# Attention stage: the fixed three weight sums per head become one, three or four, by head

**Profile.** How to read it: one execution, slowest core, us unless ns; L and a number is a source line. 1 busy time by engine, 2 the same in 40 slices (tenths; PEclk the granted TensorE clock), 3 DMA queues, 4 the chain that set the end, 5 groups by cost and what they waited for, 6 DMA issues and landing times. The chain is left out here.

```text
span 2346.2 us, 31772 instructions; the slowest of 8 cores (2323.6 to 2346.2 us)
## 1 busy us (share of the span) xinstructions
PE 1983.2 (85%) x11804; PEld 1095.8 (47%) x11804; DVE 1552.5 (66%) x1564; ACT 748.7 (32%) x875; POOL 220.8 (9%) x340
## 2 busy tenths in 40 slices
PE   1355266879797898999999999999999796999997
PEld 1343244768686743444444444444444342344443
DVE  6787577657575746776767676767888577545542
ACT  3443367546464511233333333332111353000000
POOL 0000000000000000011111011100110121111110
PEclk9677687989898999999999999999999899999998
DMA  8888988899999699988888888887775488645551
GB/s 222 279 285 268 227 225 194 203 222 209 205 213 205 159 330 337 319 286 287 293 290 295 295 295 290 287 288 259 264 263 181 163 281 275 245 188 193 208 212 47
DMA packets 94042, 573.98 MB, mean 245 GB/s; under 512 B 11202, under 2 KB 11458, under 8 KB 37186
## 3 DMA queue, kind: packets, MB, share of 16 engines
q1 hardware_dynamic: 46546, 327.61, 40.7%
q0 software_dynamic: 46192, 240.15, 37.8%
q10 hardware_dynamic: 1152, 4.19, 0.4%
HBM read 579.25 MB, written 48.23 MB: 267 GB/s over the span
## 5 line engine op out<-in xcount | busy, mean ns | idle before, releaser
L1354 PE MATMUL pu<-xnT 128*128 128x512 bf16 x2048 | 452.5, 379 | 0.0
L1354 PE MATMUL pg<-xnT 128*128 128x512 bf16 x2048 | 452.5, 379 | 0.0
L201 DVE TENSOR_REDUCE ppcol<-ppv 128x1 f32<-128x2048 f32 x116 | 263.0, 2280 | 79.7 <-DMA ppv<-wgu 79.7
L1354 PEld LDWEIGHTS pu<-xnT 128*128 128x128 bf16 x2048 | 200.5, 98 | 241.6
L1354 PEld LDWEIGHTS pg<-xnT 128*128 128x128 bf16 x2048 | 200.3, 98 | 241.2
L911 PE MATMUL pw<-xnT 128*128 128x256 bf16 x2048 | 258.6, 282 | 58.6 <-DMA xnT<-wo 31.3
L1561 PE MATMUL pd<-k,wdt 128*128 128x512 bf16 x1056 | 234.6, 384 | 17.3 <-DVE hq L1634 11.5
L1370 ACT ACTIVATE xnT<-hst 128x1024 f32<-128x1024 f32 x60 | 63.4, 1057 | 562.3 <-DVE hst L1445 562.3
L911 PEld LDWEIGHTS pw<-xnT 128*128 128x128 bf16 x2048 | 200.8, 101 | 88.7 <-issue 62.0
L1561 PEld LDWEIGHTS pd<-k,wdt 128*128 128x128 bf16 x1056 | 104.4, 99 | 145.6 <-issue 24.2
L1394 DVE TENSOR_SCALAR xnT<-wgu_i 128x2048 bf16<-128x2048 int32 x128 | 157.1, 1227 | 22.9 <-DVE wgu_i L1389 22.5
(11 more groups left out here) (228 smaller groups left out, 2367.1 us busy)
## 6 DMA issues: line engine op xcount, KB each, us to landing
ppv<-wgu SPq DMA_DIRECT2D x128, 1024.0 KB, 9.8
wguf<-wgu SPq DMA_DIRECT2D x128, 1024.0 KB, 7.9
wdf<-wd POOLq DMA_DIRECT2D x76, 1024.0 KB, 9.7
wdf<-wd SPq DMA_DIRECT2D x52, 1024.0 KB, 7.0
xnT<-wo POOLq DMA_DIRECT2D x32, 1024.0 KB, 12.3
h_spill<-hst POOLq DMA_DIRECT2D x60, 512.0 KB, 4.9
hq<-h_spill POOLq DMA_DIRECT2D x60, 512.0 KB, 5.7
xt<-x_tm POOLq DMA_DIRECT2D x16, 1024.0 KB, 8.6
```

Source lines behind the costliest of these rows:

```text
L201: v.reduce_sum(ppcol[:, n:n + 1], pp_v[n % NPV][:], axis=AX.X, apply_absolute_value=True).then_inc(s_ppv, 1)
L1354: mm = t.matmul(heads(bank[:, 512 * th:512 * (th + 1)], 4), wgu_t[k % NWT][:, 128 * c:128 * (c + 1)], k1r4[:, 4 * th:4 * (th + 1), c, :], ...
```

**Starting point.**

| what | value |
|---|---|
| measured time | 2336.08 us (2332.79 to 2336.58, 3 runs) |
| profiled execution | 2347.76 us; span of its slowest core (5) 2346.2 us |
| spans of the 8 cores | 2323.6 to 2346.2 us, granted clock 0.931 to 0.937 |
| PE, DVE, ACT, POOL busy | 85%, 66%, 32%, 9% |
| DVE sum of one tile (L201) | x116 in all, 2280 ns each |
| first and last start of the heads' first DVE instruction (L1094) | 388.1, 786.9 us |
| waits on Wo and on Wg, 400 to 880 us | PE pw L911 <- DMA xnT<-wo 31.3 us in 12; <-wgt 27.2 us in 9 |
| wait of the sums on their tile, 400 to 880 us | 36.2 us in 12, the longest 21.4 |
| the three sums of head 13 start at | 752.83, 759.53, 762.32 us |
| from issue to landing, a tile of w_gate_up for a sum | median 9.8 us over the whole program |

**Computes.**

```python
xn = layernorm(x)                                    # (4, 2048, 2048)
# attention, 16 heads of 128: compressed keys (softmax) + sliding window (tanh cap, softmax)
ao = c_out + sw_out                                  # per head
inter = einsum('btgf,gfi->btgi', ao, Wg)             # 4 groups of 4 heads, Wg (4, 512, 2048)
attn = inter.reshape(b, t, 4 * 2048) @ Wo            # Wo (8192, 2048)
# feed-forward with ternary weights
scale = clip(mean(abs(w)), 1e-5)                     # over ALL of w_gate_up (16384 x 2048), and of w_down
wq = clip(round(w / scale), -1, 1) * scale
ffn = bitlinear(silu(a) * b, w_down);  a, b = split(bitlinear(xn, w_gate_up))
out = x + attn + ffn
```

**Change tried.** The number of sums of a head now comes from a table: one in heads 4, 8 and 12, four in heads 1, 2, 5, 6, 9 and 10, three in the other seven; 48 in all, as before. `sum_slot` does those of one of the three places in the head. A head with one does it in the middle place (behind the eviction of the transposed output); a head with four does two there, one after the other, and one in each other place. Loads, buffers, and the order of the tiles are the same.

```diff
             tiles = list(range(PPV[2], PPV[3]))
+            sums_of = [1 if h in (4, 8, 12) else 4 if h % 4 in (1, 2) and h < 12 else 3
+                       for h in range(H)]
...
+            def sum_slot(h, slot):
+                for n in range({1: (0, 1, 0), 3: (1, 1, 1), 4: (1, 2, 1)}[sums_of[h]][slot]):
+                    pp_sum_v(v, tiles.pop(0))
...
                     scale_sw(h - 1, 2)
-                pp_sum_v(v, tiles.pop(0))
+                sum_slot(h, 0)
                 if h:
                     combine(h - 1)
                 evict_c(h)
                 if h:
                     evict_out(h - 1)
-                pp_sum_v(v, tiles.pop(0))
+                sum_slot(h, 1)
                 mask(h, 4, s_m4)
-                pp_sum_v(v, tiles.pop(0))
+                sum_slot(h, 2)
```

**After the run.** Run time stayed within half a per cent, up by 0.22%.

| | before | after |
|---|---|---|
| median of 15 interleaved runs | 2336.58 us | 2342.98 us |
| ratio of the runs, 95% interval | | 1.0022 (1.0011 to 1.0032) |

The changed kernel is 0.22% slower: 5.1 us (2.6 to 7.5). The ratio leaves out the executions of either kernel in which the cores of one die were held back, so it is smaller than the distance of the two medians.

A forecast was written before the change was run, and what follows sets the result against it. Attention stage bound by DMA in heads starting a group, by PE and VectorE about level in ordinary heads. Gain of 9 to 15 us against cost of 12 to 20 us: about 2 us slower, 2338 us, range 2325 to 2349.

The forecast's parts named there:

- 9 to 15 us of gain: Heads 4, 8 and 12: Wo unit lands about 3 us earlier, clock may hold; 3 to 5 us each.
- 12 to 20 us of cost: Six four-sum heads: longer PE waits for VectorE, plus the fourth sum's tile load, partly hidden behind waits for Wo.
- the 13.7 us of the cost: Six four-sum heads: PE waits about 2.3 us longer in each for VectorE, 13.7 us for six.
- Up to 1.7 us more per head from a clock that holds: Fetching heads: with a shorter wait for the Wo unit the clock may hold, another 1.7 us.
- Cost of 2.3 us of TensorE time in each of six heads: One more 2.28 us sum between output eviction and next head's scores; PE waits about 2.3 us longer.
- The forecast's way to a faster kernel: Four-sum heads hide half their cost behind Wo, group starts give back 5 us: 2327 us; chance 0.29 faster by over 0.2%.
- A wait of the fourth sum for its own tile: Four-sum heads: tile load starts some 10 us before the sum; landing takes 13.5 us in a full stretch.
- DMA room in the head behind the fetch, none in the one after it: Heads after a Wg fetch: the first has DMA room (0.72), the one after it none (0.99).

**Why the prediction was right, and where its terms were not.**

The forecast was about 2 us slower, 2338 us, within 2325 to 2349; measured were 2342.98 us and a ratio of 1.0022 (1.0011 to 1.0032), 5.1 us slower. The direction and the balance of two opposed terms were right, but the number had luck in it. The forecast hardly chose a side (chances of 0.29 faster, 0.35 within 0.2%, 0.36 slower), and the 2 us were the small rest of two large terms. The middles of its two ranges, 9 to 15 us of gain and 12 to 20 us of cost, differ by 4 us; the 2 us come out with the 13.7 us of the cost that it had worked out, less 12. The terms in turn:

**The main cause.** The change takes two sums out of each of three heads and puts one more into each of six, at a place where TensorE then waits for VectorE. The kernel is slower because that costs more than the loads taken out of the three heads give back. Against a second profile of the kernel before, of an execution at its median time (the profile meant below where the kernel before is given in means of the cores), the three heads that fetch Wg became 4.0, 3.2 and 3.7 us shorter, 10.9 us in all, and the six with four sums 2.1 to 2.7 us longer, 14.8 us in all (the 2.7 us of head 1 are the least certain part, as its length differs by up to 6.1 us between the cores). The balance is 3.9 us; the whole stage is 4.2 us longer, and the rest of the kernel is the same. Each half was also run by itself: with the six tiles left out altogether and no head of four sums the kernel took 8.7 us less than before (4.2 to 12.9), and with an extra reduction in the six heads, at the same place and without a load, 12.2 us more (7.0 to 17.3). The two leave 3.5 us, against the 5.1 measured.

**Gain of 9 to 15 us from the fetching heads: right, at its lower end.** The forecast was that the Wo unit, and not the Wg tiles, would come about 3 us earlier per head. The wait for that unit went from 5.6 us per fetching head to 2.8 (mean of the cores), 8.4 us for the three; the waits for Wg stayed (23.0 and 22.7 us per core). Over the whole stage the waits for Wo fell less, from 22.7 us per core to 17.6: outside the fetching heads they rose from 5.9 to 9.2. That it is the loads and not a freer VectorE was shown by leaving the six tiles out altogether and giving VectorE two reductions of resident tiles per fetching head in their place: still 10.5 us less than before (6.5 to 14.3).

**Up to 1.7 us more per head from a clock that holds: so in half of the fetching heads.** The block of matmuls behind the wait for the Wo unit took 3.57 us (mean) in the kernel before, which is TensorE's lower clock (1.2 GHz); undisturbed blocks take 1.91 (2.4 GHz). In the changed kernel it took 1.91 us in 12 of the 24 fetching heads of the 8 cores, over 3.4 us in 5, and lengths between in 7; the mean was 2.60 us. That is 1.0 us per head, 2.9 us for the three. Together with the 8.4 us of shorter waits that is 11.3 us, close to the 10.9 us by which the heads became shorter. The granted clock of these heads rose from 0.81 to 0.86. The length of the wait alone does not decide it: after 3.22 us the block took 3.31 us on one core, after 3.09 us 1.91 on another. Part of this was lost again elsewhere: in the heads with four sums and those behind them (2, 3, 6, 7, 10 and 11) slower blocks cost 1.9 us per core, where the kernel before had none.

**Cost of 2.3 us of TensorE time in each of six heads: right.** Two sums behind one another (4.47 us) stand between the eviction of the turned output and the next head's window product, and TensorE's wait for the scaled output went from 0.32 to 2.51 us in such a place, from 11.2 to 22.9 us over the stage. The place decides: the extra reduction without a load, moved ahead of the eviction, where VectorE waits 2.1 us for TensorE, changed nothing (0.7 us less, from 3.7 less to 2.3 more). The forecast's way to a faster kernel, that the four-sum heads were waiting for Wo anyway and would hide half of this, had little to stand on: in heads 2, 5, 6, 9 and 10 of the kernel before these waits were 0 to 0.4 us each, and only head 1 had more (2.8). Nor did a group start give back 5 us, as that way assumed, but 3.6.

**A wait of the fourth sum for its own tile: it hardly came.** The forecast had the tile land 13.5 us after its issue, and the sum 10 us behind it. In the changed kernel the fourth sum stands 9.4 us behind the end of the first, which starts its load. The tile landed in 6.1 to 6.7 us in heads 1, 2, 5 and 9 and in 7.7 to 7.9 us in heads 6 and 10 (medians of the cores); the 13.5 us had been read in the stretch of the fetch itself. Of the 48 fourth sums of the 8 cores 44 found their tile landed, and four, in heads 6 and 10, waited 0.9 to 2.0 us. The range of 12 to 20 us for the cost held, with 14.8.

**DMA room in the head behind the fetch, none in the one after it: right, and it may count for more than the forecast said.** In the change as made this does not show, because TensorE already loses the time to VectorE. It showed when, in the heads with four sums, two of them were moved into VectorE's idle time with the loads of the change: instead of the gain of 9 to 14 us expected of this the kernel was 7.9 us slower than before (4.9 to 10.7). The heads directly behind a fetch, with a DMA share of about 0.7, were back at 24.1 us, but the next two took 24.7 to 26.1 us instead of 22.4, and the waits for Wo rose to 30.1 us. So a fourth sum has two prices in a full head, 2.2 us of VectorE at a place without slack and the wait for a Wo unit that shares the DMA with one more megabyte; they overlap, and taking away one uncovers the other. The size of the second is not settled: of the growth with the moved sums, blocks at the lower clock behind the waits were 5.8 us per core (1.9 in the change), the DMA share in heads 2, 3, 6, 7, 10 and 11 was 0.90 to 0.96 and not full, and the first of the moved sums also started its load 2.0 us earlier in the head. No run separated the additional loads from their new times. The tile loads are started by SyncE and those of Wo by GpSimd, yet they share the time: Wo loads started in heads 6 and 10 landed after 11.7 and 11.4 us before, and after 14.1 and 13.9 with the sums moved. The Trainium skill states in "DMA: Bandwidth & Descriptors", section "Issuing engines are not separate DMA queues", that transfers started by different engines run on the same 16 DMA engines and interleave; the trace agrees.

**Where the freed DMA time went.** The change's purpose needs the tiles to move from a full stretch into an empty one. Averaged over the cores, the DMA's idle time (one minus its share, times the length) in the head behind a fetch did not shrink but grew, from 5.3 to 7.6 us (heads 5, 9 and 13), and the share in the two heads after it went from 0.94 and 0.95 to 1.00 in both. That taking the loads out of the fetching head widens the gap behind it shows also with the six tiles left out altogether and three sums in the heads behind: 8.1 us idle. Which load does it is less sure. One reading fits: before, the last load that the fetching head starts, at 735.3 us in head 12, began just as a Wo unit landed (735.06 us) and ran until 746.8 us, into the head behind; the change took it out too and moved it to a full head, and in the head behind the fetch no tile load can start until its first sum ends, 14.6 us into head 9 of core 0 of the changed kernel. No run tested a fetching head with two sums, which would keep one more load there, so this part is argued and not shown.

**What to carry to other kernels.**

When background work is moved between stretches, price it twice, on the engine that does it and on the DMA that feeds it, and do so in the stretch that receives it. A wait that is taken away may have covered another: test the engine's part with a repetition on resident data, and the load's part separately, before adding up. A wait taken from TensorE can also give back its clock, and a new one can cost it, so the length of the block behind the wait is part of the price. With a prefetch of fixed depth a load starts when a buffer comes free, so moving the sums does not move the loads into the DMA's idle time by itself.

**What the runs showed that was not expected.**

- Two profiles of one unchanged kernel differed by 3.7 us in the mean length of a 420 us stage, nearly as much as the change under study: 0.8 to 1.0 us in each fetching head. A change of a few us has to be read against a profile whose time is near the median.
- Head 1 spreads widely over the cores of one execution, from 22.9 to 30.4 us in the first profile of before and from 24.5 to 30.6 us in the change, where the other heads agree within 3.7 us. In the change the two short ones (24.5 us) wait at most 0.2 us for Wo there and the others 2.5 to 5.6 us. With the extra reduction in VectorE's idle time cores 0, 2, 4 and 6 took 22.4 or 22.5 us and cores 1, 3, 5 and 7 took 27.7 to 28.2. What decides which cores wait was not pursued.
- With six further reductions at the place of the fourth sum and no further load the fetching heads were hardly shorter than in the kernel before (36.8, 36.6 and 36.1 us against 37.3, 36.9 and 36.5), though the DMA share in the two heads ahead of them fell from about 0.95 to 0.84: room ahead of the fetch did little for the fetch.
